# The router of a fused attention and mixture-of-experts kernel: scores summed on TensorE, scaling in one operation a tile, layer norm of two groups moved, filler matmuls added

### What is the reference?

```python
qkv = x @ w_qkv                                   # q, k, v
q_proj = elu1(einsum('bhnd,hdf->bhnf', q, proj))  # elu1(x) = x + 1 if x > 0 else exp(x)
k_proj = elu1(einsum('bhnd,hdf->bhnf', k, proj))
kv = einsum('bhnf,bhnd->bhfd', k_proj, v)
z = 1 / (einsum('bhnf,bhf->bhn', q_proj, k_proj.sum(2)) + 1e-8)
attn = einsum('bhnf,bhfd->bhnd', q_proj, kv) * z[..., None]
x = layernorm(x + attn @ w_out + b_out)
expert = argmax(x @ wr + br)                      # the router
h = gelu(x @ w1[expert] + b1[expert])             # computed for the chosen expert only
out = layernorm(x + h @ w2[expert] + b2[expert])
```

### What does the change do?

- `project` puts the input's part of the scores into the same PSUM tile: after each two tiles' products one matmul of the identity with `x_score` is added to them. The copy `mid_score` and its semaphore go, so that the scores stay in PSUM until `route` has read them, and the next `project` waits for `score_ready`.
- `route` makes the scores by one `scalar_tensor_tensor` a tile (four a group) out of PSUM, in place of two `tensor_tensor` over the group.
- `ranks` starts with a matmul of the identity with `next_row`, so that the counts come out with the free rows added; `rows` has one operation less, and copies `next_row`.
- The layer norms of groups 6 and 7 move from ScalarE (4 activations each) to GpSimd (4 `tensor_scalar` each), and VectorE makes the shift of group 7 ahead of `rows(6)`.
- TensorE gets 12 filler matmuls ahead of the projection of group 6 (they write a bank of the projection's pair, so they wait for its readers) and 12 after the ranks of group 5, ahead of the first turn of the third stage.

The declarations of four tiles and three semaphores that go are left out here:

```diff
@@ -467,6 +461,15 @@
                 reach(pool, x1_ready, g - 1)
                 g_.tensor_tensor(rstd[:, par, :], var_eps[:, par, :], minus_half[:, :], ALU.pow).then_inc(rstd_ready, 1)
 
+            def layer_norm(g):
+                par, ring = g % 2, g % XR
+                pool.wait_ge(shift_ready, g + 1)
+                pool.wait_ge(rstd_ready, g + 1)
+                for i in range(GT):
+                    last = g_.tensor_scalar(x1[:, ring, i, 0:D], res[:, par, i, :], rstd[:, par, i:i + 1], shift[:, par, i:i + 1],
+                                            ALU.mult, ALU.add)
+                last.then_inc(x1_ready, 1)
+
             def token_numbers(g):
                 ring = g % XR
                 if g == 0:
@@ -525,8 +528,10 @@
             scatter(G - 3, range(0, 2))
             inverse_deviation(G - 2)
             scatter(G - 3, range(2, GT))
+            layer_norm(G - 2)
             token_numbers(G - 1)
             inverse_deviation(G - 1)
+            layer_norm(G - 1)
             scatter(G - 2, range(GT))
             scatter(G - 1, range(GT))
             inverse_deviations(0)
@@ -674,22 +679,33 @@
                                   start=True, stop=True, skip_group_check=True)
                 last.then_inc(attn_pre, 1)
 
+            def stay_awake(n):
+
+                for _ in range(n):
+                    mm(bank[2][:, :], ones_bf[:, :], share[:, :].to_broadcast([P, 512]), start=True, stop=True)
+
             def project(g):
                 pe.wait_ge(attnT_ready, g + 1)
                 reach(pe, res_ready, g)
-                reach(pe, mid_ready, g)
+                reach(pe, score_ready, g)
                 for i in range(GT):
-                    last = mm(o_tiles[:, i // 2, i % 2, :], attnT[:, g % 2, i * P:(i + 1) * P], wout_sb[:, :],
-                              start=True, stop=True)
+                    mm(o_tiles[:, i // 2, i % 2, :], attnT[:, g % 2, i * P:(i + 1) * P], wout_sb[:, :],
+                       start=(i % 2 == 0), stop=False, skip_group_check=True)
+                    if i == 0:
+                        pe.wait_ge(xw_ready, g + 1)
+                    if i % 2:
+                        last = mm(o_tiles[:, i // 2, :, D:D + E], ident[:, :], x_score[:, g * GT + i - 1:g * GT + i + 1, :],
+                                  start=False, stop=True, skip_group_check=True)
                 last.then_inc(out_pre, 1)
 
             def ranks(g):
 
                 pe.wait_ge(onehot_ready, g + 1)
                 reach(pe, next_ready, g)
-                reach(pe, row_ready, g)
+                reach(pe, pick_ready, g)
                 slots = s_bank[:, 64:64 + (GT + 1) * E]
-                mm(slots, before[:, :], onehot[:, :, :].rearrange("p i e -> p (i e)"), start=True, stop=False)
+                mm(slots, ident[:, :], next_row[:, :].unsqueeze(1).to_broadcast([P, GT + 1, E]), start=True, stop=False)
+                mm(slots, before[:, :], onehot[:, :, :].rearrange("p i e -> p (i e)"), start=False, stop=False)
                 for i in range(GT):
                     last = mm(s_bank[:, 64 + (i + 1) * E:64 + (GT + 1) * E], ones_bf[:, :],
                               onehot[:, i:i + 1, :].to_broadcast([P, GT - i, E]), start=False, stop=(i == GT - 1))
@@ -737,7 +753,7 @@
                     pe.wait_ge(attnT_ready, G)
                 if t == 2:
                     pe.wait_ge(res_ready, G)
-                    pe.wait_ge(mid_ready, G)
+                    pe.wait_ge(score_ready, G)
                 reach(pe, yx_ready, t - 3)
                 for k in range(FC):
                     pe.wait_ge(hT_ready, FC * t + k + 1)
@@ -755,9 +771,13 @@
 
             for s in range(G):
                 group_step(s)
+            pe.wait_ge(res_ready, G - 2)
+            pe.wait_ge(score_ready, G - 2)
+            keep_awake(12)
             project(G - 2)
             attend(G - 1)
             ranks(G - 3)
+            stay_awake(12)
             turn(0)
             weights_of(0)
             up(0)
@@ -897,12 +917,7 @@
             keep_rows(0)
             gelu(0)
             keep_rows(1)
-            tile_step(0)
-            layer_norm(G - 2)
-            for s in range(1, 4):
-                tile_step(s)
-            layer_norm(G - 1)
-            for s in range(4, NT):
+            for s in range(NT):
                 tile_step(s)
 
 
@@ -1004,10 +1019,6 @@
                 reach(dve, x1_ready, g - 1)
                 v.tensor_tensor(res[:, par, :, :].rearrange("p (a i) d -> p a i d", a=2), o_tiles[:, :, :, 0:D],
                                 x_all[:, g * GT:(g + 1) * GT, :].rearrange("p (a i) d -> p a i d", a=2), ALU.add).then_inc(res_ready, 1)
-                dve.wait_ge(xw_ready, g + 1)
-                v.tensor_tensor(mid_score[:, par, :, :].rearrange("p (a i) d -> p a i d", a=2), o_tiles[:, :, :, D:D + E],
-                                x_score[:, g * GT:(g + 1) * GT, :].rearrange("p (a i) d -> p a i d", a=2),
-                                ALU.add).then_inc(mid_ready, 1)
                 dve.wait_ge(res_ready, g + 1)
                 for i in range(GT):
                     last = v.bn_stats(stats[:, i, :], res[:, par, i, :])
@@ -1029,12 +1040,10 @@
             def route(g):
                 par = g % 2
                 dve.wait_ge(rstd_ready, g + 1)
-                dve.wait_ge(mid_ready, g + 1)
-                v.tensor_tensor(scaled[:, :, :], mid_score[:, par, :, :], rstd[:, par, :].unsqueeze(2).to_broadcast([P, GT, E]),
-                                ALU.mult).then_inc(scaled_ready, 1)
-                dve.wait_ge(scaled_ready, g + 1)
-                v.tensor_tensor(score[:, :, :], scaled[:, :, :],
-                                br_sb[:, :].unsqueeze(1).to_broadcast([P, GT, E]), ALU.add).then_inc(score_ready, 1)
+                for i in range(GT):
+                    last = v.scalar_tensor_tensor(score[:, i, :], o_tiles[:, i // 2, i % 2, D:D + E], rstd[:, par, i:i + 1], br_sb[:, :],
+                                                  ALU.mult, ALU.add)
+                last.then_inc(score_ready, 1)
                 dve.wait_ge(score_ready, g + 1)
                 v.tensor_reduce(top[:, :], score[:, :, :], AX.X, ALU.max).then_inc(top_ready, 1)
                 dve.wait_ge(top_ready, g + 1)
@@ -1051,14 +1060,9 @@
             def rows(g):
                 ring = g % XR
                 dve.wait_ge(rank_pre, g + 1)
-                if g:
-                    dve.wait_ge(next_ready, g)
                 slots = s_bank[:, 64:64 + (GT + 1) * E].rearrange("p (i e) -> p i e", e=E)
-                v.tensor_tensor(row_of[:, :, :], slots[:, 0:GT, :], next_row[:, :].unsqueeze(1).to_broadcast([P, GT, E]),
-                                ALU.add).then_inc(row_ready, 1)
-                dve.wait_ge(row_ready, g + 1)
-                v.tensor_tensor(next_row[:, :], slots[:, GT, :], next_row[:, :], ALU.add).then_inc(next_ready, 1)
-                v.tensor_tensor(row_pick[:, :, :], row_of[:, :, :], onehot[:, 0:GT, :], ALU.mult).then_inc(pick_ready, 1)
+                v.tensor_tensor(row_pick[:, :, :], slots[:, 0:GT, :], onehot[:, 0:GT, :], ALU.mult).then_inc(pick_ready, 1)
+                v.tensor_copy(next_row[:, :], slots[:, GT, :]).then_inc(next_ready, 1)
                 dve.wait_ge(pick_ready, g + 1)
                 if g >= XR:
                     dve.wait_ge(scattered[ring], 16 * GT * (g // XR))
@@ -1206,9 +1210,9 @@
             weights_of(0)
             weights_of(1)
             tile_step(0)
+            shift_of(G - 1)
             rows(G - 2)
             tile_step(1)
-            shift_of(G - 1)
             route(G - 1)
             for s in range(2, NT + 1):
                 tile_step(s)
```

More of the change, by code:

```diff
@@ L130, in build @@
         x1 = sb("x1", [P, XR, GT, RW])
-        mid_score = sb("mid_score", [P, 2, GT, E])
-        scaled = sb("scaled", [P, GT, E])
         score = sb("score", [P, GT, E])
@@ L139, in build @@
         next_row = sb("next_row", [P, E])
-        row_of = sb("row_of", [P, GT, E])
         row_pick = sb("row_pick", [P, GT, E])
@@ L245, in build @@
         x1_ready = sem("x1_ready")
-        mid_ready = sem("mid_ready")
-        scaled_ready = sem("scaled_ready")
         score_ready = sem("score_ready")
@@ L253, in build @@
         rank_pre = sem("rank_pre")
-        row_ready = sem("row_ready")
         pick_ready = sem("pick_ready")
```

### Where does the old version spend its time?

The page is one execution under the profiler, slowest core; times in us unless marked ns, Lnnn a source line. Parts: engine busy times, 40 slices in busy tenths (PEclk is TensorE's granted clock), DMA queues, the critical chain, the costliest instruction groups (busy, mean ns, idle before and its releaser), DMA issues.

```text
span 234.6 us, 5871 instructions
## 1 busy us (share of the span) xinstructions
PE 195.6 (83%) x1684; PEld 155.7 (66%) x1690; DVE 166.4 (71%) x539; ACT 141.4 (60%) x374; POOL 127.8 (54%) x161
## 2 busy tenths in 40 slices
PE   7989999999898987887874499899999999999000
PEld 2668887888564444445433189789999999999000
DVE  1577686877376899999998874777777776776500
ACT  3488887878476457547644527576666676666000
POOL 8329283646500107548548343563888775868860
PEclk9999999999999999999998757999999999999955
DMA  4899999999840000011011286863787777851100
GB/s 116 228 382 412 413 408 407 413 413 375 237 126 0 0 3 26 23 46 35 26 36 35 89 210 179 221 180 79 210 239 229 194 235 214 221 158 38 34 6 0
DMA packets 28416, 40.45 MB, mean 172 GB/s; under 512 B 3497, under 2 KB 18126, under 8 KB 28384
## 3 DMA queue, kind: packets, MB, share of 16 engines
q1 hardware_dynamic: 26112, 35.80, 47.9%
q0 software_dynamic: 2272, 4.27, 5.3%
HBM read 17.95 MB, written 22.56 MB: 173 GB/s over the span
## 4 chain that ended last, share of the span: by engine, by line
PE 54%; POOL 13%; issue 13%; DVE 9%; ACT 5%; DMA 2%; SPq 1%; DVEq 0%; ACTq 0%; POOLq 0%
PE pair L298 15%; PE pair L731 13%; PE pair L744 9%; POOL out_dram L506 5%; POOL sorted_rows L487 5%; PE bank L598 5%; PE bank L744 3%; POOL rstd L468 2%; PE pair L724 2%; PE pair L682 1%; POOL rstd L502 1%; PE bank L578 1%; PE pair L568 1%; DMA w_slot<-in_L_ffn_w_dram 1%; DMA wqkv_sb<-in_L_attn_w_qkv_dram 1%
## 5 line engine op out<-in xcount | busy, mean ns | idle before, releaser
L884 ACT ACTIVATE qfeat<-pair,w_sb 128x128 f32<-128x128 f32 x156 | 44.6, 368 | 26.9 <-PE pair L731 26.9
L731 PE MATMUL pair<-xsT,w_slot 128*128 128x128 f32 x312 | 43.3, 284 | 1.9 <-DMA w_slot<-in_L_ffn_w_dram 1.5
L487 POOL DMA_INDIRECT sorted_rows<-x,dest x32 | 31.8, 995 | 18.3 <-issue 11.3
L731 PEld LDWEIGHTS pair<-xsT,w_slot 128*128 128x128 f32 x312 | 39.6, 199 | 2.6 <-issue 2.6
L298 PE MATMUL pair<-wkv_part,xT_all 128*128 128x256 f32 x192 | 33.7, 320 | 1.9 <-ACT vals L811 0.8
L298 PEld LDWEIGHTS pair<-wkv_part,xT_all 128*128 128x128 f32 x192 | 28.4, 188 | 5.2 <-issue 5.2
L298 PE MATMUL pair<-xT_all,wq_part 128*128 128x512 f32 x96 | 31.7, 456 | 0.0
L744 PE MATMUL pair<-w_sb,qfeat 128*128 x232 | 31.6, 280 | 0.0
L838 ACT ACTIVATE qexp<-pair,minus_one 128x512 f32<-128x512 f32 x32 | 20.6, 678 | 15.5 <-PE pair L298 15.5
L515 POOL TENSOR_TENSOR ksum<-kfeat 128x512 f32<-128x512 f32 x12 | 16.2, 1350 | 25.0 <-DVE kfeat L954 25.0
L506 POOL DMA_INDIRECT out_dram<-x_all x26 | 26.0, 999 | 7.0 <-issue 5.8
(11 more groups left out here) (161 smaller groups left out, 362.4 us busy)
## 6 DMA issues: line engine op xcount, KB each, us to landing
sorted_rows<-pad_rows SPq DMA_DIRECT2D x11, 1584.0 KB, 21.9
w_slot<-in_L_ffn_w_dram SPq DMA_DIRECT2D x39, 256.0 KB
x_all<-in_L_attn_x_dram SPq DMA_DIRECT2D x8, 256.0 KB, 5.3
w_sb<-in_L_ffn_w_dram SPq DMA_DIRECT2D x4, 512.0 KB, 13.8
x_all<-sorted_rows SPq DMA_DIRECT2D x26, 66.0 KB, 2.7
xs<-sorted_rows SPq DMA_DIRECT2D x13, 66.0 KB, 2.9
w_sb<-in_L_ffn_b_dram SPq DMA_DIRECT2D x1, 512.0 KB, 7.3
sorted_rows<-x,dest POOLq DMA_INDIRECT x32, 2.4
```

The source lines that it names most:

```text
L487: g_.indirect_dma_start(out=sorted_rows, out_offset=bass.IndirectOffsetOnAxis(ap=dest[:, ring, i:i + 1], axis=0), in_=x1[:, ring, i, :], i ...
L731: last = mm(h_bank[t % 2][:, k * P:(k + 1) * P], w1_slot[:, t % WB, k * P:(k + 1) * P], xsT[:, t % 2, :], start=True, stop=True)
L884: a_.activation(hT[:, t % 2, k * P:(k + 1) * P], h_bank[t % 2][:, k * P:(k + 1) * P], ACT.Gelu, bias=w2_sb[:, bass.ds(w_at[t] + (FF + D + ...
```

### What were the times without the change?

| | |
|---|---|
| time, median of 3 runs | 237.29 us (234.86 to 238.7) |
| the profiled execution | 236.34 us |
| its span | 234.6 us |
| TensorE (matmul) busy | 195.6 us, 83% |
| VectorE busy | 166.4 us, 71% |
| ScalarE busy | 141.4 us, 60% |
| GpSimd busy | 127.8 us, 54% |
| mean granted TensorE clock | 0.945 of full |

### Did it help?

The edit cost 1.2% of the run time.

The changed kernel took 238.89 us, median of 10 runs (237.92 to 239.69); the kernel before took 236.29 us in 10 runs (234.77 to 238.7). The ratio is 1.0121, with a 95% interval of 1.0092 to 1.015: 1.2% slower, some 2.9 us. The two profiled spans are 234.6 and 237.6 us.

What follows compares the result with a forecast made beforehand. The prediction took VectorE to bound the second stage, the low clock the passage, and TensorE's wait for ScalarE the stretch at 151 us. Terms -1.5 - 1.5 - 1.0 = -4.0 us took 237.3 to 233.3 us, range 229.5 to 237.5.

Steps and rivals of the forecast that it cites:

- Step 1: Second stage, VectorE nearly always busy: removing its small router operations saves 0.25 us a group over six groups, about -1.5 us.
- the term that I had set to zero: Second stage, VectorE: four scalings out of PSUM should cost about what the two operations over the group cost.
- Step 2: Passage to third stage: a clock that stays up gains 3 to 4 us, fillers cost +2 us, net -1.5 us.
- Step 3: Near 151 us: layer norms moved to GpSimd gain 1.5 us, less 0.5 us for the third down block's wait.
- The way to the other side: Passage: first filler at fallen clock takes twice as long, delays groups 6 and 7 by 5 us; about 239 us; no own chance.

### Why was the prediction wrong?

I had forecast 233.3 us (229.5 to 237.5), a gain; it became 238.89 us, a loss of 1.2%. The gains and losses of single runs below are differences of their ratios to the kernel before, which was measured beside each of them.

**The main cause.** The loss is the router's part of the change, which I had counted as a gain of 1.5 us. With the router alone put back to the old form, and both fillers (twelve matmuls each whose results nobody reads, there to keep TensorE's clock up) and the moved layer norms kept, the kernel took 232.83 us, a ratio of 0.9839 to the kernel before, where the full change had 1.0121: 6.7 us. The new router keeps the scores in the projection's PSUM tile until VectorE has made the scores of the group. What I had put at nothing is that the next work on this tile now waits for them, behind the attention's result. The first filler writes a bank of that tile, so it could not start in TensorE's idle time (123.9 to 128.3 us) but only behind it, and ahead of the projection of group 6: 5.28 us on the path. Written to another bank in that idle time, with nothing else changed, the kernel took 236.03 us (0.997), 3.6 us less than the full change. The second piece is the scoring with one operation a tile: two operations a group brought 1.7 us back. Nor is the loss one of the fillers alone: with the new router and neither filler the kernel took 240.52 us (1.0172), 4.1 us more than the kernel before.

**Step 1, the second stage gets 1.5 us shorter: wrong sign.** I added up the operations that go, because VectorE is busy nearly all the time there. But its chain has two waits that they had filled. The copy of the score sums stood between the residual and the statistics, which start 0.7 us behind the residual with or without it. The operations for the row numbers stood between the variance and the shift, where VectorE waits for GpSimd's inverse deviation: in the changed kernel it stands idle for 0.25 us there, and from the variance to the shift it is 1.33 us in both. What was left was the term that I had set to zero: four operations of 128x8 in place of two of 128x32 make the piece from the shift to the maximum 0.74 us and not 0.53, on the chain, in each group. By the residual of group 5 this comes to 1.05 us in the two traces. Undoing it brought 1.7 us in all; the rest came in the passage, where the first filler then started 1.05 us earlier and took 4.44 us and not 5.28. The Trainium skill, "VectorE: DVE Perf Modes", in its section on the TRN2 errata, says that a fixed latency is paid per instruction, so that many small tiles pay it for each tile. It speaks of operands in SBUF, and these scores come from PSUM; the trace has the same shape, since four instructions took 0.62 us from start to end and two that made the same numbers 0.41 us.

**Step 2, the fillers: +2 us for their time, 3 to 4 us back from the clock, -1.5 us in all.** The net came out near this (against the new router with neither filler 1.2 us less, which is within the noise), and that is luck, since both halves were off. I took the first filler to delay the projection by part of its time and the projection's input to be the attention. The diff has a wait for the scores of group 5 ahead of it, and VectorE makes these behind its last operation on the attention of group 6. The filler therefore starts at 128.27 us, after the projection's input was ready, with a clock that had fallen to the 1.2 GHz level in the idle time ahead of it: twelve matmuls of 0.44 us, 5.28 in all, where in the idle time and at 2.4 GHz the same twelve take 2.79 (and not the 4.6 us at most that I had from one matmul's recorded 0.38 us). Leaving it out gave 237.41 us (1.0043), 1.8 us less. The second filler was worth more than I gave it: without it the kernel took 242.77 us (1.0247), 3.0 us more, since the clock was at 0.50 from 141 to 150 us. The Trainium skill, "TensorE: Matmul & The Clock Gate", in its first part, says that the throttled state is the default and that activity releases the throttle; the granted clock of these runs agrees (0.50 against 1.00 from 141 to 150 us, without the second filler and with it).

**Step 3, the layer norms off ScalarE: -1.5 us, with 0.5 us off it for the third down block.** In the two traces the norm of group 7 had held TensorE up by 0.9 us, and that is gone; the norm of group 6 had cost it nothing (the up blocks beside it stood 1.90 us apart, as they do undisturbed). The third down block waits 1.02 us for the scores of group 7, but this replaces a wait of 0.82 us for the chosen experts of that group, and the stretch is only 0.16 us longer. That makes some -0.7 us against the -1.0 that I counted: the sign was right, and both terms too large. The move was never run alone; that the fillers and the moved norms together, with the old router, gain 3.8 us (0.9839) fits such a gain, and doesn't show its share.

**The way to the other side.** I had named one that ended at about 239 us: the filler at a fallen clock, twice as long, holding back groups 6 and 7 by 5 us. The filler did this, but the agreement of the time is partly luck. The clock was won, 1.00 from 135 us on, and the filler's own net cost was 1.8 us; the rest of the loss is the router's, which this rival left out. Its condition could be read from the diff and from the order of VectorE's work round 126 us before, and it lay outside the range that I gave.

**What the parts come to.** Against the full change: the first filler in the idle time 3.6 us, the two scoring operations 1.7 us, the whole router 6.7 us. About 1.4 us is the difference of these. The intervals are of the same size, and the two parts overlap (a part of the 1.7 us was a shorter first filler), so it is no more than a hint. The traces have candidates for it, none run alone. With the filler in the idle time the projection of group 6 still starts 0.75 us behind the attention's end, for the scores; the clock then falls to 0.68 from 129 to 132 us, and the attention's two sets of eight matmuls take 1.87 and 1.95 us, where with the old router the clock was at 1.00 and they took 1.06 and 1.04 us. Each projection has two more matmuls, of the identity (four records in the trace), and the third down block has its 0.16 us.

### What carries over to other kernels?

A buffer that is kept live for longer to save a copy also moves everything that was to use it next: look at who writes it after, filler matmuls included, and at what time the last reader now comes. Put a filler in time in which its engine is idle in any case: here the same twelve matmuls cost 1.8 us behind such a time, and in it they cost nothing. Give it a bank of its own that nobody reads, and look at when that bank comes free and not only at the filler's place in the program. An operation taken off a busy engine brought nothing here where the next one waits for another engine's answer or for the one before; measure from start to start round the loop before counting it.

### What did the runs show of the hardware?

- The price of a filler depends on when it starts: 12 matmuls of 128x512 in bf16 took 2.79 us at the granted clock of 1.00 and 5.28 us at 0.51, begun after 4.44 us of idle time.
- Between two stretches of work a second filler of 2.6 us was worth 3.1 us at the end, by the clock alone: the runs with and without it differ in nothing else (1.0043 and 1.0172, the first filler absent in both).
- A `scalar_tensor_tensor` over 8 columns of PSUM is recorded with 0.22 us alone (the median of 32), and four of them in a row take 0.62 us, so that each next one starts some 0.13 us behind the one before.
